# AdaLN transformer block on eight cores: rotary work of the first K tiles moved ahead of weight splitting on three engines

**Profile.** One profiled execution on the slowest core, in us unless ns is written; L12 is line 12 of the kernel. 1 busy time (PEld: TensorE's weight loads), 2 busy tenths in 40 slices (PEclk: granted clock), 3 DMA queues, 4 the chain that ended last, 5 costly groups with the idle time before them and its releaser, 6 DMA issues.

```text
span 113.7 us, 2307 instructions; the slowest of 8 cores (112.6 to 113.7 us)
## 1 busy us (share of the span) xinstructions
PE 106.0 (93%) x855; PEld 75.5 (66%) x855; DVE 76.2 (67%) x192; ACT 64.8 (57%) x114; POOL 69.5 (61%) x64
## 2 busy tenths in 40 slices
PE   6998599999999999889999999999999999999990
PEld 2423276868898786566556676886656558889860
DVE  2549745899955963699977984264664999980032
ACT  4602877594496979997699998991752003003000
POOL 7987044489999888645699999999208008200000
PEclk9999999999999999999999999999999999999999
DMA  2799999999999899999747285889400000000011
GB/s 51 170 238 284 313 362 282 294 261 290 261 245 317 176 299 345 283 277 310 284 130 287 79 299 133 261 236 318 170 3 0 0 0 0 0 0 0 6 46 46
DMA packets 13783, 20.92 MB, mean 184 GB/s; under 512 B 2070, under 2 KB 5398, under 8 KB 13772
## 3 DMA queue, kind: packets, MB, share of 16 engines
q1 hardware_dynamic: 13616, 20.63, 60.7%
q10 hardware_dynamic: 156, 0.14, 0.7%
HBM read 20.51 MB, written 0.26 MB: 183 GB/s over the span
## 4 chain that ended last, share of the span: by engine, by line
PE 55%; DVE 18%; ACT 10%; DMA 5%; POOL 5%; issue 4%; SPq 1%; DVEq 0%; POOLq 0%; ACTq 0%
PE ps L1575 11%; DMA xk<-in_x_keys 5%; PE ps L1396 5%; PE ps L1537 5%; PE ps L1328 4%; PE ps L1362 4%; PE ps L1142 3%; PE ps L1430 3%; ACT wm L641 3%; DVE wq_lo L916 3%; PE ps L1165 3%; POOL rot L530 3%; PE ps L381 3%; PE ps L382 2%; PE ps L383 2%
## 5 line engine op out<-in xcount | busy, mean ns | idle before, releaser
L524 POOL TENSOR_TENSOR wq_lo<-wq_raw,wq_hi 128x512 fp32r<-128x512 f32 x10 | 14.9, 1495 | 8.6 <-ACT wq_hi L646 8.6
L381 PE MATMUL ps<-wq_hi,h_lo 128*128 128x512 f32 x36 | 15.5, 432 | 0.1
L596 POOL TENSOR_TENSOR w_lo<-w,w_hi_later 128x512 fp32r<-128x512 f32 (+1 forms) x8 | 8.0, 1025 | 11.4 <-DVE hid L1106 6.5
L383 PE MATMUL ps<-wq_hi,h_hi 128*128 128x512 f32 x36 | 14.2, 393 | 0.0
L382 PE MATMUL ps<-wq_lo,h_hi 128*128 128x512 f32 x36 | 14.1, 391 | 0.0
L1575 PE MATMUL ps<-w,hid_t 128*128 128x256 f32 x56 | 12.4, 379 | 0.0
L745 ACT ACTIVATE probs<-ps 128x512 f32<-128x512 f32 (+1 forms) x16 | 11.0, 702 | 1.2 <-PE ps L1374 1.0
L1244 PE MATMUL ps<-twos 128*128 128x512 f32 (+2 forms) x22 | 10.3, 619 | 1.5 <-DVE twos L825 1.1
L1575 PEld LDWEIGHTS ps<-w,hid_t 128*128 128x128 f32 x56 | 10.5, 190 | 1.3
L974 DVE CUSTOM_DVE_ANT_0 masked<-ps,mask_late 128x512 bf16<-128x512 f32 x16 | 10.7, 688 | 0.6 <-PE ps L1328 0.5
L787 ACT ACTIVATE hid_t<-ps 128x512 f32<-128x512 f32 (+1 forms) x4 | 2.1, 542 | 14.7 <-PE ps L1561 14.7
(11 more groups left out here) (158 smaller groups left out, 246.8 us busy)
## 6 DMA issues: line engine op xcount, KB each, us to landing
wm<-in_wmod SPq DMA_DIRECT2D x4, 1024.0 KB, 9.8
w<-in_w1t SPq DMA_DIRECT2D x3, 1024.0 KB, 13.4
w<-in_w2t SPq DMA_DIRECT2D x3, 1024.0 KB, 7.2
wm<-in_wmod SPq DMA_DIRECT2D x4, 512.0 KB, 9.2
wq_raw<-in_qkv_w SPq DMA_DIRECT2D x2, 1024.0 KB, 12.1
xk<-in_x_keys SPq DMA_DIRECT2D x4, 256.0 KB, 6.1
wq_raw<-in_qkv_w SPq DMA_DIRECT2D x4, 256.0 KB, 8.9
ow<-in_out_w SPq DMA_DIRECT2D x1, 1024.0 KB, 16.1
```

The lines of the kernel that those rows point to most:

```text
L381: eng.matmul(out_ap, l_lo, r_hi, start=k == 0, stop=False, skip_group_check=True)
L383: mm = eng.matmul(out_ap, l_hi, r_hi, start=False, stop=k == len(lhs) - 1, skip_group_check=True)
L524: pool.tensor_tensor(wq_lo[:, n, k, :], wq_raw[:, n, k, :], wq_hi[:, n, k, :].bitcast(F32), ALU.subtract).then_inc(s_wql_pool, 1)
L596: pool.tensor_tensor(w1_lo[n][:, k, :], w1[n][:, k, :], w1_hi(n, k).bitcast(F32), ALU.subtract).then_inc(s_w1l, 1)
```

**Timings so far.**

| what | value |
|---|---|
| median of 3 runs (lowest, highest) | 115.66 us (115.63, 115.84) |
| profiled execution, its own time | 115.52 us |
| its span on the slowest core, and range over the cores | 113.7 us, 112.6 to 113.7 us |
| PE busy (share of the span) | 106.0 us (93%) |
| VectorE (DVE), ScalarE (ACT), GpSimd (POOL) busy | 76.2, 64.8, 69.5 us |
| chain that ended last, by engine | PE 55%, DVE 18%, ACT 10%, DMA 5%, POOL 5% |

**Task.**

```python
mod = (silu(c) @ wmod)                       # sa, ca, ga, sb, cb, gb; 512 columns each
h = layernorm(x) * (1 + ca) + sa             # x is (2, 512, 512), float32
q, k, v = split(h @ qkv_w + qkv_b)           # 32 heads of 16
q, k = rope(q), rope(k)                      # x1*cos - x2*sin, x2*cos + x1*sin
probs = softmax(q @ k.T / sqrt(16) + causal_mask)
x = x + ga * ((probs @ v) @ out_w + out_b)
h = layernorm(x) * (1 + cb) + sb
idx = argmax of each block of 32 of (h @ c1_w.T @ c2_w.T)     # 1792 columns, 56 blocks
x = x + gb * (relu(h . w1[idx]) @ w2t[idx])
```

**Change tried.** Nothing is computed that was not before; orders on three engines change. GpSimd: of the twelve lows, GpSimd's ten stay on it, but V's low 0 now follows the rotary sums of units 0 and 1, low 1 the sum of unit 2, and lows 2 and 3 the sum of unit 3; Q's low 0 also waits until all low parts of h are written. VectorE: Q's lows 2 and 3 follow the rotary products of units 0 and 1 and precede the stack low of unit 0. ScalarE: V's highs 0 and 1 follow the stack high of unit 0, V's highs 2 and 3 that of unit 1; the weighing of the gate's four blocks moves behind the stack high of unit 2 (blocks 0 and 1) and behind the copy of key tile 0 (blocks 2 and 3), and that copy moves behind the stack high of unit 3.

```diff
--- before.py
+++ after.py
@@ -539,10 +539,18 @@
                 pool.tensor_tensor(dst, wm[:, slot, 0, :], wm[:, slot, k, :], ALU.add).then_inc(s_added, 1)
 
             for part, k in POOL_LOW[0:6]:
+                if (part, k) == (1, 0):
+
+                    pool.wait_ge(s_hlo, len(H_STEPS))
                 weights_low(part, k)
             for u in range(KQ_UNITS):
-                if u < KB:
-                    weights_low(*POOL_LOW[6 + u])
+                if u == 2:
+                    weights_low(*POOL_LOW[6])
+                elif u == 3:
+                    weights_low(*POOL_LOW[7])
+                elif u == 4:
+                    weights_low(*POOL_LOW[8])
+                    weights_low(*POOL_LOW[9])
                 rope_add(u)
             for k in range(1, KB):
                 add_weighed(0, k)
@@ -679,8 +687,6 @@
             weights_high(1, 0)
             for k in range(1, KB):
                 weights_high(1, k)
-            for k in range(KB):
-                weights_high(2, k)
 
             def stack_high(u):
                 act.wait_ge(s_rope, u + 1)
@@ -700,11 +706,16 @@
                                    ).then_inc(s_kc[half], 1)
 
             stack_high(0)
-            weigh(0)
+            weights_high(2, 0)
+            weights_high(2, 1)
             stack_high(1)
+            weights_high(2, 2)
+            weights_high(2, 3)
             stack_high(2)
+            weigh(0, range(0, 2))
+            stack_high(3)
             copy_keys(0)
-            stack_high(3)
+            weigh(0, range(2, KB))
             copy_keys(1)
             stack_high(4)
 
@@ -935,12 +946,13 @@
                 tile, low = (qc, 1) if kind == "q" else (kc[:, j], 3)
                 dve.tensor_tensor(tile[:, :, low, :], rot[:, u % 2, :, :], tile[:, :, 0, :], ALU.subtract).then_inc(s_kql, 1)
 
-            for part, k in DVE_LOW[0:2]:
-                weights_low(part, k)
             dve.wait_ge(s_rope_in, 16)
 
             for u in range(KQ_UNITS):
                 rope_parts(u)
+                if u == 1:
+                    for part, k in DVE_LOW:
+                        weights_low(part, k)
                 if u >= 1:
                     stack_low(u - 1)
             stack_low(KQ_UNITS - 1)
```

**Effect.** Change in run time: +1.3%.

The changed kernel takes 1.0127 times the time before (95% interval 1.0065 to 1.0189), about 1.5 us more. Its median is 118.03 us against 115.75 us before in the same sessions. The median counts all four executions and the ratio only the fast ones: it leaves out the profiled one (119.03 us), in which one core's clock was lower. On the profiled execution its spans are 114.5 to 117.2 us, against 112.6 to 113.7 us.

The account below looks back on a forecast made before the run. ScalarE was taken to set the end where the change acts, with TensorE nearly full; its idle time of 5.4 to 6.8 us against 5.2 gave likeliest 115.66 + 1.0 = 116.7 us, range 115.3 to 117.6.

Parts of the forecast that it names:

- ScalarE's instructions up to Q's stack set the end: At the change, ScalarE sets the end: idle 5.4 to 6.8 us against 5.2, Q's stack and transposes 0.2 to 1.6 us later.
- V's late lows: V's low blocks 1 and 3, each later on GpSimd, may hold TensorE 0.5 us, mostly inside the same delay.
- the early rotary sums of units 0 and 1 buy nothing in the end: Unit 0's sum ends near 29.3 instead of 31.4 us, but that 2.1 us goes to V's four highs on ScalarE.
- unit 2's products: On VectorE, behind Q's two lows and one stack low, they start near 33.1 us, no earlier than by 0.2 us.
- ScalarE's wait for the sum of unit 2: ScalarE, with less left to fill in, waits 1.6 to 2.6 us for the rotary sum of unit 2.
- those for the sums of units 0 and 3: ScalarE waits some 3.4 us for the sum of unit 0 and 0.4 to 0.8 us for that of unit 3.
- Q's lows took 2.51 us and not 3.44: Q's two lows, 3.44 us, run on VectorE behind unit 1's products, from 29.2 to about 32.3 us, beside GpSimd's work.
- The way it would have been faster: Q's lows take half as long, units 2 and 3 come a microsecond earlier: 115.2 us; chance of faster 0.18.

**Why the change made the kernel slower, and by more than foreseen.**

The main cause: the changed kernel takes 2.03 us more between the last matmul of the first K unit and the transposes of Q's stack (21.67 against 19.64 us on the same core), because two orders chosen in it cost 2.0 and 1.6 us side by side, and repairing one leaves the other. On ScalarE the weighing of the gate's blocks (2.5 us) and a key copy stand behind the rounded rotary stacks of units 2 and 3, although ScalarE is idle for 3.0 us ahead of unit 2's. On GpSimd the low parts of V's weight blocks 1 and 3 (V's lows) stand behind rotary sums, and TensorE waits for them (idle 0.99 and 0.68 us). With the weighing alone put ahead of unit 2's stack the transposes came 0.39 us earlier, with V's lows alone put one rotary sum earlier they came no earlier, with both 1.21 us, and with key tile 0's copy put ahead of unit 3's stack as well the whole came back (19.60 us; time 1.0009 of before, interval 0.9955 to 1.0062).

- **That ScalarE's instructions up to Q's stack set the end.** Right, but it was half of it. In the changed kernel ScalarE's idle time before Q's stack is 7.3 us against 5.2 before, and the difference, 2.1 us, is the delay of Q's stack (2.02 us). The forecast put V's late lows at 0.5 us of TensorE's time, mostly inside ScalarE's delay. They were inside it indeed, yet nearly as large as it: with the weighing moved, the transposes still came 1.64 us later than before, behind the two unchanged waits. That moving the weighing and the lows together gave 1.21 us confirmed it.
- **That the early rotary sums of units 0 and 1 buy nothing in the end.** Right. The first rounded stack (stack high) came 1.9 us earlier and the second 3.3 us, but the third only 0.3 us (10.29 against 10.57). With the second of VectorE's two lows of Q moved behind unit 2's products it came 1.3 us earlier still: VectorE's lows and the stack low behind them held it. The forecast had unit 2's products begin 0.2 us earlier than before; they began 0.24 us later (32.32 - 25.10 = 7.22 us against 6.98 us).
- **The mis-sized term: ScalarE's wait for the sum of unit 2.** It was put at 1.6 to 2.6 us and is 3.00; those for the sums of units 0 and 3, put at 3.4 and 0.4 to 0.8 us, are 3.67 and 0.67. Q's lows took 2.51 us and not 3.44, which helped, but the stack low of unit 0 behind them took 1.78 us, where an undisturbed one takes 0.68, and the sum of unit 2 took 1.67 us and not 1.3. So the idle time came to 7.3 us, above the upper bound of 6.8, and the transposes came 2.03 us later, where 0.2 to 1.6 us were forecast. The timed loss, about 1.5 us, is above the likeliest +1.0 us and still within the forecast range of times. That is in part luck: it is smaller than the loss of the stage for a reason that the forecast did not have (below).
- **The way it would have been faster.** It rested on Q's lows taking half as long, 1.7 us, once GpSimd's row of lows was over. They took 2.51 us: GpSimd only had other work of the same kind then. VectorE's timeline, changed kernel, core 6, and under it GpSimd's:

```profile
28.01 2.51 DVE L927 TENSOR_TENSOR wq_lo<-wq_raw,wq_hi 128x512 fp32r<-128x512 f32 x2
30.44 1.78 DVE L947 TENSOR_TENSOR kc<-rot,kc 128x512 f16<-128x512 f32 x1
32.32 0.69 DVE L937 TENSOR_TENSOR rot<-ps,rotary_sb 128x512 f32<-128x512 f32 x1
32.93 0.68 DVE L940 TENSOR_TENSOR rot<-ps,rotary_sb 128x512 f32<-128x512 f32 x1
33.53 0.68 DVE L947 TENSOR_TENSOR kc<-rot,kc 128x512 f16<-128x512 f32 x1
```

```profile
26.97 3.00 POOL L530 TENSOR_TENSOR rot<-rot 128x512 f32<-128x512 f32 x2 [0.17 <-DVE rot L940]
29.96 1.71 POOL L524 TENSOR_TENSOR wq_lo<-wq_raw,wq_hi 128x512 fp32r<-128x512 f32 x1
33.69 1.67 POOL L530 TENSOR_TENSOR rot<-rot 128x512 f32<-128x512 f32 x1 [2.02 <-DVE rot L940]
35.32 1.27 POOL L524 TENSOR_TENSOR wq_lo<-wq_raw,wq_hi 128x512 fp32r<-128x512 f32 x1
```

The stack low at 30.44 us begins while GpSimd's low of 29.96 us runs and ends 0.55 us after that one's end (31.67); the one at 33.53 us, begun before GpSimd's sum, takes 0.68 us, and the sum is the long one (1.67 against 1.27 us). The Trainium skill, "SBUF — State Buffer", section "Who interferes with whom", says that a VectorE instruction with both inputs in SBUF and a GpSimd instruction that reads SBUF exclude each other, and that the second to start waits for the first. The rows agree in both orders, to within 0.13 us.

Why the timed loss (1.5 us) is less than the stage's 2.03 us: in the kernel before, GpSimd's low of V's block 0 stands ahead of the first rotary sum, so that sum cannot begin before V's weights have arrived. Core 7 of the kernel before, ScalarE's highs of V and GpSimd's low 0:

```profile
27.31 2.20 ACT L646 ACTIVATE wq_hi<-wq_raw 128x512 fp32r<-128x512 f32 x4 [3.34 <-DMA wq_raw<-in_qkv_w]
28.02 1.30 POOL L524 TENSOR_TENSOR wq_lo<-wq_raw,wq_hi 128x512 fp32r<-128x512 f32 x1 [1.65 <-ACT wq_hi L646]
```

On the five cores where the stage began early (24.4 to 24.9 us) GpSimd stood idle 0.8 to 1.65 us for that low, and the stage took 19.9 to 20.7 us; on the three where it began late (26.1 to 26.3 us) it did not wait, and the stage took 19.6 us. So an early start was partly lost there. The change takes this wait away, since V's low 0 now follows two sums: no core waits for V's weights, and seven cores took 21.7 us whenever they began. Over the eight cores the stage takes 20.1 us before and 21.7 us after in the mean, 1.6 us more. That this is why the timed loss is smaller is argued from these rows; no run isolated it.

**What to carry to other kernels.**

Work brought forward frees nothing unless the next wait of the same chain moves too: follow each engine's queue to the last consumer, and look at what stands in the queue behind a long idle stretch, as it is the first candidate to stand before it. When two delays lie side by side and end close together (here within 0.4 us), repairs tried one at a time look worthless; try them together. Where cores or executions start a stage at different times, count from an event at its head: in each of five variants of the changed kernel this repeated within 0.03 us over the cores, while the timed ratios had intervals of half a per cent and more. Compare it on all cores all the same: in the kernel before the stage still hung on a transfer from outside it and varied by 1.1 us.

**What the runs showed of the hardware.**

Once it waits for no transfer, the stage of the change is nearly free of noise, and what lies ahead of it is not: unit 0's last matmul of the projection began between 24.4 and 26.3 us on the eight cores of one execution of the kernel before, between 24.1 and 26.5 us in those of five variants with single orders moved, and between 25.0 and 27.8 us in the changed kernel's, where core 4's late start went with a granted clock of 0.92 in the first 17 us. A VectorE subtraction of two 128x512 operands in SBUF took 0.68 us alone or when begun first. Begun behind GpSimd's it took longer the more of that one was left: 1.78 us with 1.23 us of it left (changed kernel), 1.13 us with about 0.6 us left (the kernel with Q's second low on VectorE moved behind unit 2's products). GpSimd's own 1.27 us became 1.67 us the other way round. A product with its data operand in PSUM kept its 0.68 us beside a running GpSimd sum (from 27.41 us in the changed kernel, the sum from 26.97 us).
